# Expert steps at other places within the inner tiles of a feed-forward kernel

## The edit

The table of places is new for nearly all expert steps, and there is a fourth place in a tile, + 1.5, in the middle of the down products on TensorE. On VectorE place + 1 moves from behind scale_gate and h_lo to right behind the gated product; on ScalarE from behind scale_up to before it. The column maxima of w for the experts of batches 2 and 3 move to the end of the batch before (AHEAD_STEPS). In layer 2 the weight v is scaled, rounded and transposed before the activation a, not after it. The squares of the output's rms are split into two halves, one ahead of the first tile's silu and one behind it; the steps "rms", "residual", "root" and "output" move to later places. The wait of the first down products for the residual is taken chunk by chunk. Two banks and the places of the weight pieces of batch 0 change.

```diff
@@ -106,27 +106,27 @@
 
 EXPERT_USES = (["x_colmax", "w_colmax", "x_rows", "w_rows", "w_scale"] + [f"xq{k}" for k in range(NK)]
                + [f"wq{k}" for k in range(NK)] + [f"gate_up{c}" for c in range(NC)]
-               + ["a_colmax", "v_colmax", "a_rows", "v_rows", "v_scale"] + [f"aq{k}" for k in range(KH)]
-               + [f"vq{k}" for k in range(KH)] + [f"y{c}" for c in range(NC)] + ["x2T2", "x2T3"])
+               + ["a_colmax", "v_colmax", "v_rows", "a_rows", "v_scale"] + [f"vq{k}" for k in range(KH)]
+               + [f"aq{k}" for k in range(KH)] + [f"y{c}" for c in range(NC)] + ["x2T2", "x2T3"])
 USES_OF = {"columns": ("x_colmax", "w_colmax"), "rows": ("x_rows", "w_rows"), "w_scale": ("w_scale",),
            "xq01": ("xq0", "xq1"), "xq23": ("xq2", "xq3"), "wq01": ("wq0", "wq1"), "wq23": ("wq2", "wq3"),
            "products01": ("gate_up0", "gate_up1"), "products23": ("gate_up2", "gate_up3"),
-           "columns2": ("a_colmax", "v_colmax"), "rows2": ("a_rows", "v_rows"), "v_scale": ("v_scale",),
+           "columns2": ("a_colmax", "v_colmax"), "rows2": ("v_rows", "a_rows"), "v_scale": ("v_scale",),
            "aq": ("aq0", "aq1"), "vq": ("vq0", "vq1"), "y01": ("y0", "y1"), "y23": ("y2", "y3")}
 
 
 
-EXPERT_STEPS = {"w_maxima": 0, "w_maxima2": 1, "x_maxima": 3, "x_maxima2": 4, "columns": 7, "ratio": 7, "root": 7,
-                "smooth": 7, "rows": 8, "scale_x": 8, "max_x": 9, "scale_w": 9, "max_w": 10, "round_x": 10, "clip_x": 10,
-                "round_w": 11, "clip_w": 11, "w_scale": 12, "xq01": 13, "xq23": 14, "wq01": 15, "wq23": 16,
-                "products01": 17, "rescale01": 17, "v_maxima": 18, "products23": 18, "rescale23": 18, "silu": 18,
-                "gate": 19, "a_maxima": 20, "columns2": 21, "ratio2": 21, "root2": 21, "smooth2": 21, "rows2": 23,
-                "scale_a": 23, "max_a": 23, "scale_v": 24, "max_v": 24, "round_a": 24, "clip_a": 24, "round_v": 25,
-                "clip_v": 25, "v_scale": 25, "aq": 26, "vq": 27, "y01": 28, "rescale_y01": 28, "y23": 29,
+EXPERT_STEPS = {"w_maxima": 2, "w_maxima2": 3, "x_maxima": 5, "x_maxima2": 5, "columns": 6, "ratio": 6, "root": 6,
+                "smooth": 7, "rows": 7.5, "scale_x": 8, "max_x": 8, "round_x": 10, "clip_x": 10, "scale_w": 11,
+                "max_w": 12, "xq01": 12, "round_w": 12, "clip_w": 12, "w_scale": 13, "xq23": 14, "wq01": 15, "wq23": 16,
+                "products01": 17, "rescale01": 17, "v_maxima": 17, "products23": 18, "rescale23": 18, "silu": 18,
+                "gate": 18, "a_maxima": 20, "columns2": 21, "ratio2": 21, "root2": 21, "smooth2": 22, "rows2": 22.5,
+                "scale_v": 23, "max_v": 23, "scale_a": 24, "max_a": 24, "round_v": 24, "clip_v": 24, "round_a": 24,
+                "clip_a": 24, "v_scale": 25, "vq": 26, "aq": 27, "y01": 28, "rescale_y01": 28, "y23": 28.5,
                 "rescale_y23": 29, "sum01": 29, "sum23": 29, "e_root": 30, "shift": 30, "normalise": 30}
-OUTPUT_STEPS = {"rms": 0, "residual": 1, "moments": 14, "root": 15, "output": 17}
-SPLIT = 7
-assert max(OUTPUT_STEPS.values()) < 3 * SPLIT
+AHEAD_STEPS = {"w_maxima": 31, "w_maxima2": 31}
+OUTPUT_STEPS = {"rms": 2, "residual": 3, "moments": 14, "root": 21, "output": 26}
+PLACES = (0, 1, 1.5, 2)
 
 
 QUAD = 4
@@ -171,8 +171,8 @@
 PIECES_AT = {(14, "end"): (0, 1, 2), (15, "masks"): (3, 4, 5), (15, "split"): (6, 7),
              (15, "end"): tuple(range(8, FIRST_BESIDE))}
 PIECE_BANKS = (6, 7, 2, 6, 7, 3, 6, 7) + tuple((2, 5, 6, 7)[m % 4] for m in range(FIRST_BESIDE - 8)) + (
-    6, 7, 6, 7, 6, 7, 6, 7)
-PIECE_STEPS = {2: 27, 3: 28, 4: 29, 5: 30, 6: 31, 11: 32, 19: 33, 20: 34}
+    6, 7, 6, 7, 6, 7, 6, 6)
+PIECE_STEPS = {0: 27, 1: 28, 2: 29, 3: 30, 4: 31, 5: 32, 11: 33, 20: 34}
 assert len(PIECE_BANKS) == len(PIECES) and sorted(PIECE_STEPS.values()) == list(range(FIRST_BESIDE, len(PIECES)))
 SHIFT_PIECE, NORMALISE_PIECE = 8, 10
 RESIDUAL_PIECE, LN_ROOT_PIECE, X1_PIECE = 10, 14, 18
@@ -189,7 +189,7 @@
     yield from (("piece", m) for m in range(FIRST_BESIDE) if PIECE_BANKS[m] >= 6)
     yield from ((0, use) for use in EXPERT_USES[-2:])
     for b in range(1, B):
-        for at in range(3 * NI):
+        for at in (3 * it + place for it in range(NI) for place in PLACES):
             for name, where in EXPERT_STEPS.items():
                 if where == at:
                     yield from ((b, use) for use in USES_OF.get(name, ()))
@@ -210,6 +210,11 @@
 for _use in expert_order():
     EXPERT_USE[_use] = _turns[expert_bank(_use)]
     _turns[expert_bank(_use)] += 1
+
+
+def quantised_before(layer, weights):
+
+    return 2 + (not weights) if layer else weights
 
 
 class Expert:
@@ -275,7 +280,7 @@
             src = (v if layer else w) if weights else act_s
             width = HALF if layer else E
             inv = small[:, 11 if weights else 8, :]
-            act.wait_ge(self.inv_ready, b * 4 + 2 * layer + weights + 1)
+            act.wait_ge(self.inv_ready, b * 4 + quantised_before(layer, weights) + 1)
             for c in range(NC):
                 nc.scalar.activation(src[:, c, 0:width], src[:, c, 0:width], ACT.Identity, bias=plus_round,
                                      scale=inv[:, c:c + 1]).then_inc(self.rounded, 1)
@@ -338,7 +343,7 @@
             src = (v if layer else w) if weights else act_s
             width = HALF if layer else E
             for c in range(0, NC, 2):
-                pool.wait_ge(self.rounded, (b * 4 + 2 * layer + weights) * NC + c + 2)
+                pool.wait_ge(self.rounded, (b * 4 + quantised_before(layer, weights)) * NC + c + 2)
                 nc.gpsimd.tensor_scalar(src[:, c:c + 2, 0:width], src[:, c:c + 2, 0:width], ROUND + QMAX,
                                         ROUND - QMAX, ALU.min, ALU.max).then_inc(self.clipped, 1)
 
@@ -559,12 +564,12 @@
             transpose_columns(b, "v_colmax", w[:, 0, HALF:E], HALF)
 
         def rows_second(b):
+            rows_of(b, "v_rows", 4, KH, 3)
             rows_of(b, "a_rows", 5, KH, 3)
-            rows_of(b, "v_rows", 4, KH, 3)
 
         def products_second(b):
-            self.wait_drained(pe, b, f"vq{KH - 2}")
-            self.wait_drained(pe, b, f"vq{KH - 1}")
+            self.wait_drained(pe, b, f"aq{KH - 2}")
+            self.wait_drained(pe, b, f"aq{KH - 1}")
             integer_products(b, "y", KH, (0, 1))
 
         return {
@@ -579,8 +584,8 @@
             "products23": lambda b: integer_products(b, "gate_up", NK, (2, 3)),
             "columns2": columns_second,
             "rows2": rows_second,
-            "aq": lambda b: quantised(b, ("aq0", "aq1"), act_s, 2),
-            "vq": lambda b: quantised(b, ("vq0", "vq1"), v, 3),
+            "aq": lambda b: quantised(b, ("aq0", "aq1"), act_s, quantised_before(1, 0)),
+            "vq": lambda b: quantised(b, ("vq0", "vq1"), v, quantised_before(1, 1)),
             "v_scale": lambda b: rows_of(b, "v_scale", 10, NK, 4),
             "y01": products_second,
             "y23": lambda b: integer_products(b, "y", KH, (2, 3)),
@@ -639,9 +644,9 @@
                  "xq01": (8, 0), "xq23": (8, 1), "round_w": (8, 2), "clip_w": (9, 0), "wq01": (9, 0), "wq23": (9, 1),
                  "products01": (9, 2), "rescale01": (9, 2), "products23": (10, 0), "rescale23": (10, 0),
                  "silu": (10, 1), "v_maxima": (10, 1), "gate": (10, 2), "a_maxima": (11, 0), "columns2": (11, 1),
-                 "ratio2": (11, 1), "root2": (11, 2), "smooth2": (11, 2), "rows2": (12, -1), "scale_a": (12, 0),
-                 "max_a": (12, 1), "scale_v": (12, 1), "max_v": (12, 2), "round_a": (12, 2), "v_scale": (13, 0),
-                 "clip_a": (13, 0), "round_v": (13, 0), "aq": (13, 0), "clip_v": (13, 1), "vq": (13, 2),
+                 "ratio2": (11, 1), "root2": (11, 2), "smooth2": (11, 2), "rows2": (12, -1), "scale_v": (12, 0),
+                 "max_v": (12, 1), "scale_a": (12, 1), "max_a": (12, 2), "round_v": (12, 2), "v_scale": (13, 0),
+                 "clip_v": (13, 0), "round_a": (13, 0), "vq": (13, 0), "clip_a": (13, 1), "aq": (13, 2),
                  "y01": (14, 0), "rescale_y01": (14, 0), "add01": (14, 1), "y23": (14, 1), "rescale_y23": (14, 1),
                  "add23": (14, 2), "sum01": (14, 2), "sum23": (15, 1), "e_root": (15, 2), "shift": (15, 3),
                  "normalise": (15, 3)}
@@ -1437,8 +1442,11 @@
 
         def run(at):
             for places, steps, of, wanted in ((OUTPUT_STEPS, output_steps, b - 1, b > 0),
-                                              (EXPERT_STEPS, expert_steps, b + 1, b < B - 1)):
+                                              (EXPERT_STEPS, expert_steps, b + 1, b < B - 1),
+                                              (AHEAD_STEPS, expert_steps, b + 2, b < B - 2)):
                 for name, where in places.items():
+                    if places is EXPERT_STEPS and b > 0 and name in AHEAD_STEPS:
+                        continue
                     if wanted and where == at and name in steps:
```

(16 more changed lines are left out.)

## The computation

```python
def smooth_quant_linear(x, w):
    s = sqrt(max(amax_columns(x), EPS) / max(amax_columns(w), EPS))
    xs, ws = x / s, w * s
    x_scale, w_scale = amax_rows(xs) / 127, amax_rows(ws) / 127
    x_q, w_q = clip(round(xs / x_scale)), clip(round(ws / w_scale))
    return x_q @ w_q.T * x_scale * w_scale.T

gate, up = split(smooth_quant_linear(x, w))      # layer 1 of the expert
y = smooth_quant_linear(silu(gate) * up, v)      # layer 2, v is its weight
x = layernorm(x + y)

h = silu(x @ w_gate.T) * (x @ w_up.T)            # feed-forward, 1408 hidden features
y = h @ w_down.T
x = layernorm(x + y / rms(y))
```

## The kernel as it stood

| What | us |
|---|---|
| Time, median of 3 (lowest to highest) | 812.85 (810.42 to 815.97) |
| The profiled execution's own time | 812.29 |
| Its span | 810.5 |
| TensorE busy | 716.4 (88%) |
| VectorE busy | 498.3 (61%) |
| ScalarE busy | 386.4 (48%) |
| GpSimd busy | 195.8 (24%) |

### Profiler output for the unedited kernel

How to read it: one execution, slowest core, us unless ns; L and a number is a source line. 1 busy time by engine, 2 the same in 40 slices (tenths; PEclk the granted TensorE clock), 3 DMA queues, 4 the chain that set the end, 5 groups by cost and what they waited for, 6 DMA issues and landing times.

```text
span 810.5 us, 11696 instructions
## 1 busy us (share of the span) xinstructions
PE 716.4 (88%) x4565; PEld 571.0 (70%) x4574; DVE 498.3 (61%) x956; ACT 386.4 (48%) x617; POOL 195.8 (24%) x229
## 2 busy tenths in 40 slices
PE   5899999999999996689998898898988898899993
PEld 4688777887777785467676666676667676678883
DVE  4658668765587667667456567665577575643424
ACT  4345453447444633743635363646463745452324
POOL 0554344454453559411210000211000211000000
PEclk9999999999999998679999999999999999999997
DMA  9500101003200310120001130030120030000201
GB/s 324 181 16 10 44 2 40 15 1 118 66 14 2 118 54 1 66 90 1 1 27 52 53 104 0 1 130 0 53 105 0 1 130 0 20 34 1 104 1 53
DMA packets 25408, 41.17 MB, mean 51 GB/s; under 512 B 5002, under 2 KB 7690, under 8 KB 25226
## 3 DMA queue, kind: packets, MB, share of 16 engines
q1 hardware_dynamic: 23194, 37.40, 13.4%
q10 hardware_dynamic: 2160, 3.02, 1.1%
HBM read 28.88 MB, written 11.53 MB: 50 GB/s over the span
## 4 chain that ended last, share of the span: by engine, by line
PE 57%; DVE 22%; ACT 14%; issue 3%; POOL 1%; DMA 1%; ACTq 1%; SPq 0%; DVEq 0%; POOLq 0%
PE ps L1716 14%; PE ps L1730 11%; PE ps L1304 10%; PE ps L1388 3%; PE ps L1693 3%; PE ps L529 2%; PE ps L1694 2%; PE ps L1343 2%; PE ps L538 2%; DVE small L417 2%; ACT w L280 2%; DVE act_s L378 2%; DVE w L410 2%; DVE masked L1223 2%; DVE act_s L410 1%
## 5 line engine op out<-in xcount | busy, mean ns | idle before, releaser
L1716 PE MATMUL ps<-x2T_hi,weights 128*128 128x512 f32 x528 | 164.1, 392 | 0.0
L1716 PEld LDWEIGHTS ps<-x2T_hi,weights 128*128 128x128 f32 x528 | 99.9, 189 | 20.4
L1730 PE MATMUL ps<-weights,h_hi 128*128 128x512 f32 x352 | 110.8, 397 | 0.7 <-DVE h_lo L1578 0.6
L1716 PE MATMUL ps<-x2T_lo,weights 128*128 128x512 f32 x264 | 108.6, 411 | 0.4
L1601 DVE TENSOR_TENSOR silu<-ps,silu 128x512 f32<-128x512 f32 x44 | 30.4, 690 | 124.0 <-PE ps L1716 106.3
L1304 PE MATMUL ps<-wqkv_lo,xT_hi 128*128 128x512 f32 x192 | 81.3, 424 | 9.7 <-DVE wqkv_lo L1172 5.7
L1730 PEld LDWEIGHTS ps<-weights,h_hi 128*128 128x128 f32 x352 | 66.9, 191 | 16.0 <-DVE h_lo L1578 1.8
L1304 PE MATMUL ps<-wqkv_hi,xT_hi 128*128 128x512 f32 x192 | 76.6, 399 | 0.0
L1304 PE MATMUL ps<-wqkv_hi,xT_lo 128*128 128x512 f32 x192 | 76.4, 398 | 0.0
L1100 POOL TENSOR_TENSOR rot<-qkv,tab 128x256 f32<-128x256 f32 x64 | 44.8, 733 | 116.1 <-ACT qkv L989 116.1
L1730 PE MATMUL ps<-weights,h_lo 128*128 128x512 f32 x176 | 69.4, 394 | 0.0
(11 more groups left out here) (190 smaller groups left out, 1518.9 us busy)
## 6 DMA issues: line engine op xcount, KB each, us to landing
w<-in_fside_BxS2xS_dram SPq DMA_DIRECT2D x4, 1024.0 KB, 5.3
x_dram<-xb SPq DMA_DIRECT2D x4, 1024.0 KB, 4.3
xc<-x_dram SPq DMA_DIRECT2D x4, 1024.0 KB, 5.6
x_in<-in_x_dram SPq DMA_DIRECT2D x15, 256.0 KB, 3.5
xb<-x_dram SPq DMA_DIRECT2D x3, 1024.0 KB, 5.6
out_dram<-xc SPq DMA_DIRECT2D x3, 1024.0 KB, 4.3
z<-in_x_dram SPq DMA_DIRECT2D x3, 768.0 KB, 5.0
x_dram<-z SPq DMA_DIRECT2D x3, 768.0 KB, 3.5
```

What stands on the lines that cost most here:

```text
L1716: last = nc.tensor.matmul(dst[:, :], lhs, rhs, start=False, stop=(k == NK - 1 and n == 2), skip_group_check=True)
L1730: last = nc.tensor.matmul(ps[c][:, :], lhs, rhs, start=(it == 0 and n == 0), stop=(it == NI - 1 and n == 2))
```

## Expected

TensorE sets the end, so only its idle time can be won: 14 us in two batches plus 5 us in the first, less 4 us of new waits, a 15 us gain. Predicted 798 us, from 785 to 811.

## On the chip

New time over old: 0.9524, so faster.

The changed kernel took 774.79 us (median of 4, 770.9 to 777.46) against 813.24 us (median of 4): ratio 0.9524, 95% interval 0.947 to 0.9578, or 38.5 us less. The forecast was 798 us, 785 to 811: the right way, but far too little. Nearly all of the difference lies in the feed-forward part beside the experts. By the starts of the transposes of x2 the first three batches took 118.8, 119.8 and 119.6 us before and take 106.6, 106.2 and 106.2 us now; the last one, with no expert beside it, went only from 105.2 to 104.3 us. The two profiled executions are 41.4 us apart by their spans (810.5 and 769.1 us): 39.2 us in the first three batches, 0.9 us in the last, and 1.2 us ahead of them. The profiled execution of the changed kernel, 770.9 us, is the fastest of its four, so its trace shows somewhat more than the medians.

The account below looks back on a forecast made before the run.

Parts of the forecast that it names:

- the busy time of TensorE: Batch with an expert: 106.7 of 120 us busy; no matmul added or removed, so only TensorE's idle time to win.
- the first batch: First batch beside an expert: same steps at the same places, given 5 us since its weight pieces move too.
- smaller waits: TensorE's waits beyond the four largest, in two batches: about 1 us lost.
- the wait for VectorE's gated product: TensorE in two batches: 5.5 of 8.3 us go; the residual stays ahead of the second product, so not all.
- the waits of the rows: TensorE in two batches, 3.5 and 2.8 us: lose about 4.5, with smooth earlier and transposes amid the down products.
- the waits for scale_row: TensorE in two batches: 4.7 us of waits lose about 3 us.
- new waits: 4 us set against the 19 us: scale_gate behind the maxima, and layer 2's rounding chain cut in another order.
- the largest wait: TensorE's 8.3 us in four waits for the gated product; a 1.90 us column maximum stands right ahead at 488.05 us.
- The way to a slower kernel: Long steps delay scale_gate at most of 30 tiles, 1 us each: 30 lost against 19 won, 824 us; slower: 0.08.

## Review

### Why the prediction was right in direction and wrong in size

**The main cause.** TensorE sets the end, and the kernel before made it stop nine times in each batch that has an expert beside it, because steps of the expert stood on VectorE and ScalarE ahead of what TensorE needed next, or were met by TensorE before their input was ready. The change moved them, and in place of nine stops a batch has four short ones, two of them new: TensorE's idle time in the second batch fell from 13.25 to 3.05 us, and the same matmuls took 103.15 us of busy time, not 106.55. Three such batches won 12.2, 13.6 and 13.4 us, 39.2 us in all, against a gain of 38.5 us by the medians (41.4 us between the two profiled executions). The forecast had this mechanism and its direction, and it missed the time, 774.8 us against 785 to 811.

**What failed: the size of the sum, with one term put at nothing.** The forecast held the busy time of TensorE constant, gave 14 us of idle time in two batches and 5 us in the first, and took off 4 us: 15 us, where the traces show 39.2 us. The largest errors are the busy time (6.8 us in two batches), the first batch (7.2 us) and the "smaller waits" (5.2 us). The two batches won 27.1 us. Term by term, with the forecast first:

- the wait for VectorE's gated product (silu(gate) times up, which the next matmuls wait for): 5.5 of 8.3 us; 7.5 us went;
- the waits of the rows: 4.5 of 6.3 us; all 6.3 us went;
- the waits for scale_row (ScalarE's copy of the scales out of the bank): 3 of 4.7 us; all 4.7 us went;
- "smaller waits about 1": this is the worst of the waits. Those for silu and q2T (ScalarE's silu and its integers for layer 2, 1.7 us each) went, and 1.6 us at each boundary, where TensorE waits to transpose x2, fell to 0.2 us: 6.2 us in two batches. Only the four largest of eight rows had been summed, and the earlier y products and the earlier end of layer 2 were given nothing at the boundary;
- new waits, 4 us in three batches: 4.4 us in two (h_lo 2.6, column maxima 1.8), and 1.7 us in the first (column maxima 1.4, scale_gate 0.3). That is half as much again, and in other places: scale_gate, which the forecast named, is hardly among them;
- busy time: the forecast said that there was "only TensorE's idle time to win"; busy time fell by 6.8 us in the two batches.

The first five come to 7.5 + 6.3 + 4.7 + 6.2 - 4.4 = 20.3 us, the sixth to 6.8 us; together they are the 27.1 us.

**Why busy time fell.** A stop costs more than its shown wait. TensorE of the kernel before, around one stop (L1730 down product, L1693 and L1694 the unscaled products):

```profile
...
486.18 0.39 PE L1730 MATMUL ps<-weights,h_lo 128*128 128x512 f32 x1
488.80 0.50 PE L1693 MATMUL ps<-x2T_lo,weights 128*128 128x512 f32 x1 [2.23 <-DVE silu L1601]
489.14 0.40 PE L1694 MATMUL ps<-x2T_hi,weights 128*128 128x512 f32 x1
489.38 0.62 PE L1730 MATMUL ps<-weights,h_hi 128*128 128x512 f32 x2
...
```

Matmuls in a stream start every 0.23 us. Here the last one before the stop starts at 486.18 us and the next at 488.80 us: 2.62 us, or 2.39 us more than in a stream, where the row shows 2.23 us idle; the second after the stop then starts 0.34 us later, not 0.23 us. That makes 0.27 us beyond the wait, at a granted clock of 1.00 (486 to 492 us). Beside it, the granted clock was 0.72 and 0.73 in the first six microseconds of batches 2 and 3 of the kernel before, right behind the 1.6 us stop at the boundary, and 1.00 in those of the changed one. In a kernel that differed only in the order of v and a, such a stretch cost 1.6 us between two boundaries with the same instructions. Twice 1.6 us for the clock, and 0.27 us for each of ten stops fewer (nine a batch then, four now), are 5.9 of the 6.8 us, by estimate, a little over half of it the clock; the rest was not followed up. That the stop brought the clock down is not shown: with layer 2 back at its old places the same 1.6 us stop left it at 1.00. A longer stop points to it: with all the old tables under the new order of the code TensorE stood for 6.2 us in one tile of this batch, the granted clock fell to 0.50 at the end of that stop, and the batch's busy time was 108.66 us.

**The first batch, 5 us.** It won 12.2 us, like the others: TensorE's idle time fell from 11.15 to 3.06 us, and its busy time from 107.67 to 103.55 us, at a granted clock of 0.95 before and 0.98 after. The forecast gave it less because its weight pieces move too, and no row stood behind that. How much of the busy time is the clock's own ups and downs behind the attention is open.

**Why the column maxima were named first.** The forecast read the largest wait from a maximum of 1.90 us right ahead of the product. With the maxima alone back ahead of the product the kernel took 774.35 us, the same as with them behind. The wait came back (up to 3.3 us), and more than half of its price was repaid: in the second batch tile 1 is 3.64 us longer, tile 2 is 1.24 us shorter, as the columns' transposes no longer wait for the maxima, and the boundary 0.71 us; in the first batch the repayment is larger than the price. So the reading of the wait was right, and its cause is not where this gain lies. The largest single step is at tile 3, 14.02 us before and 8.61 us after: there the rows' wait for smooth (1.4 us) and the scaling of w ahead of the gated product (1.91 us) both went, and the columns' transposes now count for tile 2. With all of layer 1 at its old places tile 3 took 12.39 us and the kernel 790.4 us, 16 us more than with the maxima alone; but 9.1 us of that kernel's waits are for scale_gate, which the kernel before did not have, so these 16 us do not measure what the rest of layer 1 won. With layer 2 at its old places it took 783.9 us, 9.1 us more than the changed kernel; of that the order of the weight v and the activation a is 1.9 us by the trace.

**The way to a slower kernel was real, and the tables are what avoids it.** The forecast feared that long steps behind the product would hold up scale_gate, the rescaling that TensorE's next gate products wait for, and put that way at 824 us. In the changed kernel that wait is 0.3 us in all. With the first layer's old table under the new order of the code it was 9.1 us, and with all old tables 21.3 us, and that kernel took 820.4 us, slower than the one before. In the other direction, the new tables under the old order took 790.1 us. Both kernels also have the split squares and the other small parts. So the tables with these parts win 23 us, the order with these parts loses 7 us, and all together win 38.5 us: tables and order are not additive. A place right behind the gated product is good only for steps that were placed with it in mind.

**What stays open.** How much of the gain is due to the split squares, the chunk-wise wait and the later "rms" and "residual" was not run alone. That the old places of the output steps cost 5.8 us per batch under the new order is shown by the last batch, which has no expert (81.29 us from its first to its last gated product with the old tables, 75.53 us with the new ones); under the old order they cost nothing there, as this stretch took 75.45 us before the change and 75.53 us after it.

### What to carry to other kernels

List every wait of the engine that sets the end over one whole period, also the small ones and those at the period's edge, and sum them: that sum, plus a few tenths of a microsecond for each stop and what the clock gives back, is what a new placement can win. Here it won 20.4 of 26.5 us of idle time in two batches, with VectorE busy for 76 of the 106 us of a batch. A step on an in-order engine belongs behind whatever the bound engine needs next, and ahead of what it needs last; the table of steps and the order of the code around them have to be moved together. Removing one stop can be worth little when the next step on the same chain then waits instead.

### What was not expected of the hardware

- Busy time of the same matmuls fell from 106.55 to 103.15 us with the stops gone; 0.27 us beyond the shown wait was lost at the one stop read in detail, and about 1.6 us a batch is, by estimate, the granted clock (0.72 in the first 6 us of a batch before, 1.00 after).
- The granted clock fell to its lower level for a part of 7 us in one of two equal boundaries of one kernel (0.77 on average) and cost 1.6 us there. It came and went between profiles of nearly equal kernels (behind the same stop of 1.6 us it was 0.72 in the kernel before, and 1.00 with only the second layer at its old places), so distances between products are compared batch by batch.
- The distances are steady to 0.04 us from kernel to kernel where the instructions of a tile are the same (tile 5: 10.00 to 10.04 us in five kernels), though whole executions of one kernel spread by 1 to 7 us. Where two kernels differ by 1 or 2 us, these distances say more than the times do.
